# Two scratch sets for the router's softmax in an attention and expert layer

## The edit

The scratch tile grows from 4 x 8 to 10 x 8 columns and is used as two sets, for even and odd row tiles; every key of the dependences gets the set's number. Within a set, the logits less their maximum are written to a place of their own (key `glF`) and no longer over the logits. The chain's operations and their shapes are the same.

```diff
-        gltmp = sbt("gltmp", [128, 4 * NE], F32)
+        gltmp = sbt("gltmp", [128, 10 * NE], F32)
...
-        GL = gltmp
         for rc in range(RCO):
+            gb_ = (5 * NE) * (rc % 2)
+            GL = gltmp[:, gb_:gb_ + 5 * NE]
+            sx = str(rc % 2)
...
             b.group("tensor", fns, reads=xnd_keys + ["gw_sb"], writes=["pf6"])
-            b.op("vector", lambda E: E.tensor_tensor(
-                GL[:, 0:NE], pf[6][:, 0:NE], gb_bc[:, :], ALU.add),
-                reads=["pf6", "gb_bc"], writes=["glA"])
...
+            b.op("vector", lambda E, _G=GL: E.tensor_tensor(
+                _G[:, 0:NE], pf[6][:, 0:NE], gb_bc[:, :], ALU.add),
+                reads=["pf6", "gb_bc"], writes=["glA" + sx])
...
-            b.op("vector", lambda E: E.tensor_single_scalar(
-                GL[:, 0:NE], GL[:, 0:NE], GL[:, NE:NE + 1], ALU.subtract),
-                reads=["glA", "glB"], writes=["glA"])
-            b.op("scalar", lambda E: E.activation(
-                GL[:, NE + 2:2 * NE + 2], GL[:, 0:NE], AF.Exp),
-                reads=["glA"], writes=["glD"])
...
+            b.op("vector", lambda E, _G=GL: E.tensor_single_scalar(
+                _G[:, 3 * NE + 2:4 * NE + 2], _G[:, 0:NE], _G[:, NE:NE + 1],
+                ALU.subtract),
+                reads=["glA" + sx, "glB" + sx], writes=["glF" + sx])
+            b.op("scalar", lambda E, _G=GL: E.activation(
+                _G[:, NE + 2:2 * NE + 2], _G[:, 3 * NE + 2:4 * NE + 2],
+                AF.Exp),
+                reads=["glF" + sx], writes=["glD" + sx])
...
```

More of the change, by code:

```diff
@@ L862, in build_program @@
             b.group("tensor", fns, reads=xnd_keys + ["gw_sb"], writes=["pf6"])
-            b.op("vector", lambda E: E.tensor_tensor(
-                GL[:, 0:NE], pf[6][:, 0:NE], gb_bc[:, :], ALU.add),
-                reads=["pf6", "gb_bc"], writes=["glA"])
-            b.op("vector", lambda E: E.reduce_max(
-                GL[:, NE:NE + 1], GL[:, 0:NE], AX.X),
-                reads=["glA"], writes=["glB"])
-            b.op("vector", lambda E: E.tensor_single_scalar(
-                GL[:, NE + 2:2 * NE + 2], GL[:, 0:NE], GL[:, NE:NE + 1],
-                ALU.is_equal),
-                reads=["glA", "glB"], writes=["glD"])
@@ L873, in build_program @@
[L873 to L883, removed]
@@ new lines, in build_program @@
+            b.op("vector", lambda E, _G=GL: E.reduce_max(
+                _G[:, NE:NE + 1], _G[:, 0:NE], AX.X),
+                reads=["glA" + sx], writes=["glB" + sx])
+            b.op("vector", lambda E, _G=GL: E.tensor_single_scalar(
+                _G[:, NE + 2:2 * NE + 2], _G[:, 0:NE], _G[:, NE:NE + 1],
+                ALU.is_equal),
+                reads=["glA" + sx, "glB" + sx], writes=["glD" + sx])
+            b.op("vector", lambda E, _G=GL: E.scalar_tensor_tensor(
+                _G[:, 2 * NE + 2:3 * NE + 2], _G[:, NE + 2:2 * NE + 2],
+                -1e30, _G[:, 0:NE], ALU.mult, ALU.add),
+                reads=["glD" + sx, "glA" + sx], writes=["glE" + sx])
@@ new lines, in build_program @@
+            b.op("vector", lambda E, _G=GL: E.reduce_max(
+                _G[:, NE + 1:NE + 2], _G[:, 2 * NE + 2:3 * NE + 2], AX.X),
+                reads=["glE" + sx], writes=["glC" + sx])
+            b.op("vector", lambda E, _G=GL: E.tensor_single_scalar(
+                _G[:, 2 * NE + 2:3 * NE + 2], _G[:, 0:NE],
+                _G[:, NE + 1:NE + 2], ALU.is_ge),
+                reads=["glA" + sx, "glC" + sx], writes=["glE" + sx])
+            b.op("vector", lambda E, _G=GL: E.tensor_single_scalar(
+                _G[:, 3 * NE + 2:4 * NE + 2], _G[:, 0:NE], _G[:, NE:NE + 1],
+                ALU.subtract),
+                reads=["glA" + sx, "glB" + sx], writes=["glF" + sx])
@@ new lines, in build_program @@
+            b.op("scalar", lambda E, _G=GL: E.activation(
+                _G[:, NE + 2:2 * NE + 2], _G[:, 3 * NE + 2:4 * NE + 2],
+                AF.Exp),
+                reads=["glF" + sx], writes=["glD" + sx])
+            b.op("vector", lambda E, _G=GL: E.tensor_tensor(
+                _G[:, NE + 2:2 * NE + 2], _G[:, NE + 2:2 * NE + 2],
+                _G[:, 2 * NE + 2:3 * NE + 2], ALU.mult),
+                reads=["glD" + sx, "glE" + sx], writes=["glD" + sx])
+            b.op("vector", lambda E, _G=GL: E.reduce_sum(
+                _G[:, NE:NE + 1], _G[:, NE + 2:2 * NE + 2], AX.X),
+                reads=["glD" + sx], writes=["glB" + sx])
@@ L904, in build_program @@
+            b.op("vector", lambda E, _G=GL: E.reciprocal(
+                _G[:, NE + 1:NE + 2], _G[:, NE:NE + 1]),
+                reads=["glB" + sx], writes=["glC" + sx])
+            b.op("vector", lambda E, _rc=rc, _G=GL: E.tensor_single_scalar(
+                g_all[:, _rc * NE:(_rc + 1) * NE], _G[:, NE + 2:2 * NE + 2],
+                _G[:, NE + 1:NE + 2], ALU.mult),
+                reads=["glD" + sx, "glC" + sx], writes=[f"g{rc}"])
             b.op("vector", lambda E, _rc=rc: E.tensor_copy(
```

## The computation

```python
xn = _layernorm(x)
s = attn(xn)            # q, k: rmsnorm and rope; pattern = square(scores / 64) * causal; xn + z @ Wo.T
...
logits = einsum('bsd,ed->bse', xn, gate_w) + gate_b      # 8 logits a row
keep = the two largest of the 8
gate_score = softmax(where(keep, logits, -inf))
expert_out = einsum('bsd,edo->bseo', xn, expert_w) + expert_b
ffn = einsum('bseo,bse->bso', expert_out, gate_score)
out = x + s * silu(ffn)
```

## Where the time went without the edit

| what | before |
|---|---|
| median time of 2 runs | 2429.27 us (2428.94 to 2429.6) |
| the profiled execution's own time | 2452.69 us |
| span of the profiled core, the slowest of 8 | 2451.1 us (all: 2414.5 to 2451.1) |
| TensorE matmul busy | 1732.8 us, 71% |
| VectorE busy | 1074.4 us, 44% |
| ScalarE busy | 765.1 us, 31% |
| GpSimd busy | 468.9 us, 19% |
| chain that ended last | PE 37%, DMA 23%, DVE 14%, issue 8%, POOL 7%, ACT 6% |

### Its profile

The page is one execution under the profiler, slowest core; times in us unless marked ns, Lnnn a source line. Parts: engine busy times, 40 slices in busy tenths (PEclk is TensorE's granted clock), DMA queues, the critical chain, the costliest instruction groups (busy, mean ns, idle before and its releaser), DMA issues.

```text
span 2451.1 us, 25339 instructions; the slowest of 8 cores (2414.5 to 2451.1 us)
## 1 busy us (share of the span) xinstructions
PE 1732.8 (71%) x6768; PEld 595.6 (24%) x6768; DVE 1074.4 (44%) x1636; ACT 765.1 (31%) x914; POOL 468.9 (19%) x322
## 2 busy tenths in 40 slices
PE   0003788977893887878788888887368788687785
PEld 0001233333330212122111212123123233233332
DVE  1012665566642554545555554542363343333332
ACT  0002344544452555555555555551000000000000
POOL 0000434544451111111111111110000200300203
PEclk9856777777785557676755656669679989899898
DMA  9996221223226010101101010007313433543533
GB/s 183 116 117 109 86 91 63 89 96 98 91 83 141 9 45 7 48 24 28 46 11 44 9 45 7 22 23 222 112 39 134 147 133 133 172 138 129 176 108 103
DMA packets 145106, 213.07 MB, mean 87 GB/s; under 512 B 57288, under 2 KB 86984, under 8 KB 143440
## 3 DMA queue, kind: packets, MB, share of 16 engines
q1 hardware_dynamic: 139104, 186.26, 24.2%
q0 software_dynamic: 5872, 25.20, 8.3%
HBM read 186.30 MB, written 67.11 MB: 103 GB/s over the span
## 4 chain that ended last, share of the span: by engine, by line
PE 37%; DMA 23%; DVE 14%; issue 8%; POOL 7%; ACT 6%; another core or an unknown queue 3%; SPq 2%; DVEq 0%; ACTq 0%; POOLq 0%
DMA s_abf<-webf 10%; PE p L945 10%; PE p L759 9%; DMA s_af<-x 7%; PE p L705 6%; PE p L423 5%; ACT s_abf L718 4%; POOL s_abf L727 4%; DVE s_abf L723 3%; PE p L611 3%; DVE s_abf L733 3%; DVE s_abf L743 2%; PE p L806 2%; POOL s_af L991 1%
## 5 line engine op out<-in xcount | busy, mean ns | idle before, releaser
L718 ACT ACTIVATE s_abf<-p 128x1024 bf16<-128x1024 f32 x480 | 487.7, 1024 | 427.4 <-PE p L759 374.9
L945 PE MATMUL p<-s_abf 128*128 128x512 bf16 x2048 | 495.6, 403 | 134.8 <-DMA s_abf<-webf 86.3
L759 PE MATMUL p<-s_abf 128*64 128x512 bf16 x1280 | 432.9, 558 | 45.5 <-DVE s_abf L743 39.9
L705 PE MATMUL p<-s_abf 64*128 64x512 bf16 x1280 | 348.5, 534 | 151.6 <-DVE s_abf L723 48.6
L956 DVE SCALAR_TENSOR_TENSOR s_af<-p,s_g_all,s_af 128x512 f32<-128x512 f32 x256 | 189.9, 749 | 277.8 <-PE p L945 277.3
L945 PEld LDWEIGHTS p<-s_abf 128*128 128x128 bf16 x2048 | 204.6, 102 | 416.6 <-issue 215.2
L727 POOL TENSOR_TENSOR s_abf<-s_abf 128x1024 bf16<-128x1024 bf16 x80 | 151.4, 1892 | 759.9 <-DVE s_abf L723 759.9
L743 DVE TENSOR_TENSOR s_abf<-s_abf,s_masks 128x1024 bf16<-128x1024 bf16 x256 | 170.2, 690 | 181.4 <-POOL s_abf L727 103.0
L423 PE MATMUL p<-s_abf 128*128 128x512 bf16 x768 | 222.1, 451 | 16.0 <-DVE s_af L460 13.4
L611 PE MATMUL p<-s_abf 128*128 128x512 bf16 x512 | 160.5, 471 | 69.9 <-DVE s_tiny L532 37.8
L759 PEld LDWEIGHTS p<-s_abf 128*64 128x64 bf16 x1280 | 99.9, 121 | 333.6 <-issue 332.5
(11 more groups left out here) (73 smaller groups left out, 1095.8 us busy)
## 6 DMA issues: line engine op xcount, KB each, us to landing
s_abf<-webf SPq DMA_DIRECT2D x32, 2048.0 KB, 9.6
s_af<-x SPq DMA_DIRECT2D x48, 512.0 KB, 4.4
webf<-we POOLq DMA_DIRECT2D x8, 2048.0 KB, 77.5
vsp<-s_abf SPq DMA_DIRECT2D x32, 256.0 KB, 2.1
xnsp<-s_abf SPq DMA_DIRECT2D x64, 128.0 KB, 1.8
ksp<-s_abf SPq DMA_DIRECT2D x8, 1024.0 KB, 4.6
s_abf<-vsp SPq DMA_DIRECT2D x8, 1024.0 KB, 7.2
s_abf<-ksp SPq DMA_DIRECT2D x8, 1024.0 KB, 5.8
```

The lines of the kernel that those rows point to most:

```text
L705: _sp=sp, _ws=wsl: E.matmul(_sp[:, _u * QG:(_u + 1) * QG], kT_w[_ws].ap(_kb * 128, (_kb + 1) * 128, 64 * _u, 64 * _u + 64), qT_sl[_sl].ap( ...
L718: E.activation(_pat.ap(0, 2 * QG), _sp[:, 0:2 * QG], AF.Square),
L759: b.op("tensor", lambda E, _u=u: E.matmul(p01[64 * _u:64 * _u + 64, _u * QG:(_u + 1) * QG], v_w[_ws].ap(_kb * 128 + _u * 64, _kb * 128 + _ ...
L945: _pp=pp, _s=esl: E.matmul(_pp[:, 0:HW], xnT_dh.ap(_ki * SO + _rc * 128, _ki * SO + (_rc + 1) * 128), we_r[_s].ap(_ki * D + _h * HW, _ki * ...
```

## On the chip

Faster: a run takes 1.2% less time than it did.

The kernel became faster by more than was forecast: 2401.86 us (median of 11 runs) against 2430.02 us (median of 10 runs of the kernel before), ratio 0.9879 with a 95% interval of 0.9858 to 0.9900, that is 24 to 35 us. The forecast was 12 us, with a range that ended at 2404 us.

A forecast was written before the change was run, and what follows sets the result against it. The prediction took dependences between VectorE's small operations to pace the router, on the path to the end: 14 us gained less 2 to 3 us for tails, 11 to 12 us off 2429.3, so 2417.5 us, range 2404 to 2431.

The forecast's parts named there:

- The router is on the path, and dependence, not work, holds its pace: Router: VectorE's thirteen tiny operations per row tile wait on each other, tiles 3.47 us apart; first bias matmul waits too.
- Thirteen operations take about 2.0 us: Router on VectorE: with two chains interleaved, two operations in about 0.3 us, so thirteen take about 2.0 us.
- and with the waits that are left 2.4 us a tile: Router: waits left for ScalarE and TensorE make an estimated 2.4 us a tile, 1.1 us less than before.
- Some 13 spacings: Router: from the first interleaved tile to the sixteenth, some 13 spacings, together a gain of 14 us.
- Two to three microseconds come back, since unfinished tails stand ahead of the experts' accumulations: Router's end: more unfinished tails in VectorE's queue ahead of the experts' accumulations, a cost of 2 to 3 us.
- A new order of the expert groups may cost or hide weight loads of 9.5 us: Experts after the router: rescheduling could expose two 9.50 us loads, ending near 2437 us, or hide one, near 2408.

The follow-up runs named there:

- four sets: The change with four scratch sets instead of two, nothing else; ratio 0.9853 (0.9816 to 0.9891), 2402.78 us against 2432.7 of the kernel before the change.

## Afterwards

### Why the prediction was right in its mechanism and too small

The main cause of the measured outcome: with two scratch sets, the chains of neighbouring row tiles interleave on VectorE, and the router, which lies on the path to the end, shrinks from 58.3 to 31.5 us (medians over 8 cores). The kernel became faster by 24 to 35 us (ratio 0.9858 to 0.9900), an interval that holds the router's 26.8 us.

- "The router is on the path, and dependence, not work, holds its pace": right. VectorE was busy 62% of a steady stretch of the router before and 94% after, with the same thirteen operations a tile. What follows the first bias matmul kept its 650 us (650.9 before, 647.8 after).
- "Thirteen operations take about 2.0 us", reckoned as two in about 0.3 us, "and with the waits that are left 2.4 us a tile": this is the step that failed. After the change a tile takes 1.63 us in the steady part (19.57 us for 12 tiles): 1.53 us in which VectorE is busy, and 0.10 us of waits. Both parts were put too high. First, independent operations follow more closely than two in 0.3 us: 156 took 19.57 us, so two in 0.25 us, and VectorE is busy 0.118 us per operation, while their durations, 0.15 to 0.23 us each, add up to 2.4 us a tile. The forecast thought of two chains; since each place of a set comes free by itself, three or four tiles are at work at once (operations of tiles 11, 12, 13 and 14 start within 0.65 us). Second, the waits for ScalarE and TensorE, 0.76 us a tile before (4.5 and 3.1 us in 10 tiles), did not shrink to some 0.4 us but vanished, since another tile's operation is at hand each time. A tile thus saves 1.84 us and not 1.1, which over 13 spacings makes about 10 of the 12.5 us by which the router's gain was put too small.
- "Some 13 spacings": from the second to the sixteenth add there are 14, and the first three after the interleaving starts are the shortest (adds at 1731.44, 1732.42, 1733.43 and 1734.38 us). Over all 14, the adds took 48.05 us before (1752.13 to 1800.18) and 21.56 us after (1731.44 to 1753.00): 26.5 us in place of the 14 that were reckoned.
- "Two to three microseconds come back, since unfinished tails stand ahead of the experts' accumulations": there are more tails, but no cost showed. Behind the last add 27 operations of the chains were left instead of 17, and the last score came 15.6 us behind it instead of 14.1. The stretch after the router took 647.8 us instead of 650.9, and with four sets, which leave 53 operations, 651.6. Since the cores of one execution differ there by up to 25 us, a cost of 2 us is not excluded by these lengths.
- "A new order of the expert groups may cost or hide weight loads of 9.5 us": it did not happen. The DMA queues' order is the same, TensorE's and VectorE's differ only in the router and in some 20 us behind it, and over the cores 23 or 24 exposed weight loads stand in the chain behind it, against 23 to 25.

Which part of the change did it: with the second set alone, and the logits overwritten as before, the router took 35.9 us and the ratio was 0.9924 (0.9894 to 0.9953); with the exponential's own place alone, in one set, 48.7 us and 0.9966 (0.9932 to 1.0001). So the second set gives 22.4 us and the own place 9.6 us, each alone; together they give 26.8, less than the sum, since interleaving already fills the wait that the own place takes away. What the own place still adds to the second set is closer spacing, 1.63 us a tile instead of 1.96: VectorE is busy 1.53 us instead of 1.73 and idle 0.10 instead of 0.23. The prediction took the own place only as what frees the next tile's add; it also lets the exponential run beside the search for the second largest logit within one tile.

The rows of the kernel before held a nearer figure. With one set and no wait for the exponential, a tile still takes 2.83 us; interleaved, the same operations need VectorE 1.53 us. The forecast halved the distance of dependent operations (two in about 0.3 us) instead of asking how closely independent ones may follow. The trace of the kernel before had starts of independent operations 0.10 us apart (1758.00 and 1758.10 us) and 0.14 us apart, as this line of the next tile behind the copy that starts at 1759.83 us (start us, us, engine, line, operation):

```profile
1759.97 0.14 DVE L873 SCALAR_TENSOR_TENSOR s_gltmp<-s_gltmp 128x8 f32<-128x8 f32 x1
```

13 times that is an estimate of 1.3 to 1.8 us, made with the result known, and it holds the measured 1.63.

The Trainium skill's page "Perfetto Trace Analysis" (section "Optimizing Scalar/DVE Operations") states of the fixed overhead of data access in VectorE and ScalarE operations that the latency seen in a profile is about twice the time in which the engine is busy, since the half in which the write is acknowledged overlaps with the next instruction. This trace agrees in direction: the operations last 0.18 us on average, 1.5 times the 0.118 us of busy time for each; with four sets it is 1.8 times (0.102 us, from 12.20 us for 120).

### What to carry to other kernels

Where an engine walks through small operations that each need the one before, price the stage twice: by the distance of dependent starts (here 0.25 to 0.34 us) and by that of independent ones (here mostly 0.07 to 0.14 us). A second set of scratch, with its own names in the dependences, moved the stage here from 3.47 us a tile, near 13 times the first price, to 1.63, near 13 times the second, and hid short waits for other engines on the way. Check that the stage is on the path to the end before the price is believed: here the next stage's first matmul waited for the router's last add, since both use one PSUM bank.

### What the runs showed of the hardware that was not expected

Small VectorE operations overlap far more than their durations suggest: 156 operations of 0.15 to 0.23 us, about 28.8 us in all by the medians (2.4 us for each of 12 tiles), ran in 19.57 us, and with four sets 120 operations in 12.71 us, 0.106 us each.

The Trainium skill's page "VectorE: DVE Perf Modes" (section "The DRAIN you can't avoid") says that the next operation does not start until the pipe is empty, and that a next operation that is not held starts earlier; the page's "Rules for kernel authors" advise to lower the count of operations, not of semaphores. Here independent operations start before the one ahead has ended (1750.16 and 1750.23 us, the first 0.15 us long), and with the count unchanged the stage went from 58.3 to 31.5 us by its dependences alone; where they differ, for these 128x8 operations the measurement decides.
